# Score tiles on TensorE: two for the maximum, then two for the exponential, in place of one and one

## The diff under test

Each step is cut into two halves. In a half TensorE issues both score tiles for the maximum and then both for the exponential. The instructions, their tiles and their waits are the same, and so is the place of the middle and of the end of a step. VectorE, ScalarE, GpSimd and the DMA queues keep their order.

```diff
                 for s in range(STEPS):
-                    for j in range(4):
-                        if not last or s + LEAD < STEPS:
-                            score_a(b, s + LEAD, j)
-                        score_b(b, s, j, first)
-                        if j == 1:
+                    for half in range(2):
+                        for j in (2 * half, 2 * half + 1):
+                            if not last or s + LEAD < STEPS:
+                                score_a(b, s + LEAD, j)
+                        for j in (2 * half, 2 * half + 1):
+                            score_b(b, s, j, first)
+                        if half == 0:
                             middle(s)
                             if not (first and s == 0):
                                 values(b, s - 1, first)
```

## The program it belongs to

```python
scores = jnp.einsum('bthd,bshd->bhts', wq, wk) / jnp.sqrt(jnp.float32(DH))
probs = jax.nn.softmax(scores, axis=-1)
attn = jnp.einsum('bhts,bshd->bthd', probs, wv)
...
x = x + _L0_xattn_ref(_layernorm(x, axis=-1), ctx_1024, ctx_1024, ...)
x = x + _L0_ffn_ref(_layernorm(x, axis=-1), ...)
```

## The kernel as it stood

| what | value |
|---|---|
| median of 3 runs | 1180.27 us (1171.4 to 1181.04) |
| span of the profiled execution | 1176.9 us |
| steps of the attention, first and last Bp tile | 53.0 to 717.8 us |
| PE busy in 300 to 400 us | 84.22 us, granted clock 0.91 |
| DVE busy in 300 to 400 us | 77.52 us |
| ACT busy in 300 to 400 us | 56.90 us |

### Its profile

One profiled execution on the slowest core, in us unless ns is written; L12 is line 12 of the kernel. 1 busy time (PEld: TensorE's weight loads), 2 busy tenths in 40 slices (PEclk: granted clock), 3 DMA queues, 4 the chain that ended last, 5 costly groups with the idle time before them and its releaser, 6 DMA issues.

```text
span 1176.9 us, 26746 instructions
## 1 busy us (share of the span) xinstructions
PE 1003.2 (85%) x8084; PEld 594.0 (50%) x8085; DVE 765.7 (65%) x1726; ACT 507.3 (43%) x965; POOL 460.6 (39%) x321
## 2 busy tenths in 40 slices
PE   5799998986985996997898976279999899999996
PEld 2133433422422422432332322079889899988995
DVE  2777788885786886786688675535455455554553
ACT  3266664663672672663564553122222222222221
POOL 5016254374265264354444455313233223322322
PEclk9599997997997997897897987589999999999999
DMA  4844653754354363453462613523444434435332
GB/s 139 178 123 121 196 154 84 220 138 135 111 158 123 121 163 98 138 159 87 128 172 65 200 61 115 192 41 45 116 113 77 85 49 116 86 75 116 46 52 36
DMA packets 118470, 136.31 MB, mean 116 GB/s; under 512 B 30960, under 2 KB 108912, under 8 KB 115344
## 3 DMA queue, kind: packets, MB, share of 16 engines
q1 hardware_dynamic: 100928, 99.62, 31.5%
q0 software_dynamic: 14064, 34.51, 12.8%
q10 hardware_dynamic: 3424, 1.60, 0.5%
HBM read 83.05 MB, written 52.37 MB: 115 GB/s over the span
## 4 chain that ended last, share of the span: by engine, by line
PE 67%; DVE 12%; issue 9%; DMA 7%; ACT 3%; POOL 1%; SPq 0%; DVEq 0%; POOLq 0%; ACTq 0%
PE PV L1319 14%; PE A L1306 13%; PE PV L1179 10%; PE A L1158 9%; PE Bp L1167 7%; PE M L1077 4%; DVE mx L738 3%; DMA meta_in<-rows_d 3%; PE M L1113 3%; PE M L1085 1%; DVE rt L786 1%; PE M L1127 1%; PE M L1097 1%; DMA out_rows<-pvs,meta_id 1%; ACT pT L622 1%
## 5 line engine op out<-in xcount | busy, mean ns | idle before, releaser
L738 DVE TENSOR_REDUCE mx<-A 128x1 f32<-128x512 f32 x512 | 336.1, 685 | 147.8 <-PE A L1158 106.8
L622 ACT ACTIVATE pT<-Bp 128x512 f32<-128x512 f32 x512 | 285.6, 597 | 256.8 <-PE Bp L1167 254.8
L1158 PE MATMUL A<-kst,qst 96*128 96x512 bf16 x512 | 216.8, 424 | 91.4 <-DVE mx L738 79.8
L483 POOL DMA_INDIRECT out_rows<-pvs,meta_id x68 | 113.8, 1674 | 287.7 <-DVE pvs L1041 275.2
L1167 PE MATMUL Bp<-qst,kst 98*128 98x512 bf16 x512 | 209.9, 412 | 7.0 <-DMA qst<-mneg 3.0
L1158 PEld LDWEIGHTS A<-kst,qst 96*128 96x128 bf16 x512 | 50.6, 99 | 308.6 <-DVE mx L738 235.7
L1319 PE MATMUL PV<-whl,xnT 128*128 128x256 f16 x1632 | 191.0, 274 | 11.9 <-DVE xnT L1034 11.9
L1306 PE MATMUL A<-xT,whl 128*128 128x128 f16 x3264 | 195.4, 220 | 3.2 <-DVE xT L1024 1.8
L683 ACT ACTIVATE xt<-A 128x512 f32<-128x512 f32 x136 | 81.2, 597 | 267.4 <-DVE xnT L1034 248.4
L1306 PEld LDWEIGHTS A<-xT,whl 128*128 128x128 f16 x3264 | 189.4, 99 | 6.1 <-issue 3.6
L1319 PEld LDWEIGHTS PV<-whl,xnT 128*128 128x128 f16 x1632 | 157.3, 98 | 31.1 <-DVE xnT L1034 13.4
(11 more groups left out here) (151 smaller groups left out, 972.1 us busy)
## 6 DMA issues: line engine op xcount, KB each, us to landing
wst<-in_w SPq DMA_DIRECT2D x16, 1024.0 KB, 7.3
wsp<-wsh SPq DMA_DIRECT2D x16, 1024.0 KB, 5.0
whl<-wsp POOLq DMA_DIRECT2D x8, 2048.0 KB, 9.1
xrow<-rows_d SPq DMA_DIRECT2D x71, 128.0 KB
scr_k<-parts SPq DMA_DIRECT2D x48, 128.0 KB
kst<-scr_k SPq DMA_DIRECT2D x32, 192.0 KB, 5.0
scr_q<-parts SPq DMA_DIRECT2D x48, 128.0 KB
qst<-scr_q SPq DMA_DIRECT2D x32, 192.0 KB, 3.0
```

The lines of the kernel that those rows point to most:

```text
L483: pool.indirect_dma_start(out, bass.IndirectOffsetOnAxis(meta_id[:, 0:1], axis=0), ys, None, compute_op=ALU.add).then_inc(S["scat"], 16)
L622: nc.scalar.activation(pT[:, s % 2, j, :], Bp[:, j % 2, :], ACT.Exp).then_inc(S["exp"], 1)
L738: v.tensor_reduce(mx[:, (h // 4) % 2, h % 4, j:j + 1], A[:, j % 2, :], AX.X, ALU.max).then_inc(S["red"], 1)
L1158: mm(A[:, j % 2, :], qst[0:KS, g, h % 4, P * j:P * j + P], kst[0:KS, g, h % 4, :], start=True, stop=True).then_inc(S["a_done"], 1)
```

## Forecast, written ahead of the run

In the attention no engine was the limit alone; VectorE and TensorE took turns. Lost slots of 6 to 15 us net stood against a 2 us gain; likeliest was 1180 + 10 = 1190 us, range 1177 to 1204.

## Measured

Change in run time: +1.4%.

The change makes the kernel slower: 1195.70 us in the median (1186.71 to 1198.77) against 1177.91 us (1171.40 to 1181.04) for the kernel before, a ratio of 1.0144 with a 95% interval of 1.0093 to 1.0195. The profiled execution has a span of 1193.7 us against 1176.9 us.

What follows compares the result with a forecast made beforehand.

Steps and rivals of the forecast that it cites:

- the main mechanism: In a half of the attention where VectorE is late, no Bp tile fills TensorE's gap between A tiles: 0.22 us later.
- the lost slots: Of some 256 halves a fifth to a third end 0.22 us later: 11 to 18 us, 6 to 15 us net.
- the term for the exponentials: On TensorE, a Bp tile waiting for an exponential no longer holds back the next A tile: 2 us gain, at most 21.2.
- what is hidden: Part of the 11 to 18 us is hidden behind VectorE's small work, leaving 6 to 15 us net.
- the forecast's 0.69 us: In a half where VectorE is late, the second A tile must start one maximum, 0.69 us, after the first.
- the forecast's step that nothing changes where nothing waits: In attention halves without waits, four tiles still take the same four slots of 0.22 us, so nothing changes.
- The way to the other side: If the 21 us of TensorE's waits for the exponential held back VectorE, nearly all return: near 1165 us.

## Review

### Why the prediction was right

The forecast was 1190 us, slower by 10 us, in a range of 1177 to 1204 us. The measured time is 1195.7 us, slower by 17.8 us. The direction and the main mechanism were right, and the lost slots came out at about the size forecast; the term for the exponentials had the wrong sign, and that is the largest part found of what the forecast was short by.

**The main cause.** A tiles feed VectorE's maximum, Bp tiles ScalarE's exponential; a batch has 16 steps of two halves. TensorE works its queue in order, and in a half both Bp tiles now stand behind the second A tile. This costs in two ways. The first is the one forecast: while TensorE waits for VectorE's maximum before the second A tile, the Bp tile that used to fill that wait is not issued, and the half ends one tile, 0.21 to 0.22 us, later. It is read directly at step 12 of a batch, in a pair of runs in which GpSimd's long operations were made short: the second A tile started 0.70 us after the first in both orders, and the next half began 2.24 us after the first A tile in the old order and 2.45 us in the new. In the first batch, ten steps are longer by 0.21 or 0.22 us each. The second way is that ScalarE gets its tiles later, and it was forecast as a gain (below). With GpSimd's operations short the two together cost 10.2 us in batches 1 to 6 outside steps 0 and 1.

**How often a slot is lost.** The forecast put it at 50 to 80 halves, 11 to 18 us before what is hidden and 6 to 15 us after. In that pair of runs, steps 0 and 1 left aside, 53 halves are longer by 0.15 to 0.27 us, 11.3 us in all, and in each the second A tile came late. Of these 53, 12 (in steps 10 and 13 of batches 1 to 6) grow as much when only the second half of a step has the new order, so they belong to the exponentials; the other 41, an estimated 8.7 us, are fewer than forecast but inside its 6 to 15 us. Late A tiles are more frequent than that, and in the kernel before they cannot be counted: in the old order the second A tile stood behind a Bp tile and could not start before 0.44 us; a wait that ended in that time was hidden, and it shows only when the filler is gone. (In the lines read beforehand it comes 0.60 us after the first; the forecast's 0.69 us is the length of one maximum, and its sum does not use it.) After the change the second A tile came more than 0.26 us after the first in 104 of 244 halves, 66 of them first halves. That some of these would be hidden was right: with the new order in the first half alone, step 9 has its second A tile 0.60 us after the first and is no longer than before.

**The term with the wrong sign.** The prediction gave a later Bp tile no cost on ScalarE's side, and counted 2 us of gain because a Bp tile that waits for an exponential no longer holds back an A tile. TensorE's wait for the exponentials grew from 21.2 to 37.3 us instead; with the new order in the second half alone it was 60.0 us, in the first half alone 19.6 us. In the second half of a step the delayed Bp tile delays the exponentials and the copies on ScalarE behind them, and at the next step TensorE needs the PSUM bank they read, or the copy itself: the second Bp tile of step 9 started 1.60 us into the step in place of 1.08 us when only the second half had the new order. This needs no late A tile: in the second half of step 9 the second A tile waited for nothing, the first Bp tile still came 0.44 us after the first A tile in place of 0.22 us, and step 10 was 0.22 us longer. So the forecast's step that nothing changes where nothing waits failed as well. ScalarE is idle for more than half of the time (507.3 us busy in 1176.9), but not there. With GpSimd's operations short, batches 1 to 6 lost 5.0 us by the first half alone and 5.5 us by the second alone, and 10.2 us by both outside steps 0 and 1: about half of this loss comes by the second half, most of it by the term that was counted as a gain (step 7's 0.17 us, some 1 us of the 5.5, is a late second A tile again). From a gain of 2 us to a loss of some 4.5 us is a swing of an estimated 6.5 us, where the forecast was short by 7.8 us.

**What was not the cause.** With the long GpSimd operations in place the new order in the first half alone cost nothing (ratio 0.999, 0.9957 to 1.0023), which taken alone speaks against the main cause. VectorE's routing operations in steps 12 to 14 last until a long GpSimd operation ends, 7.9 us in most batches, and where each falls depends on the order; those steps took 1.5 us less with the first half alone and 5.3 us more with the full change. With GpSimd's operations short the full change still cost 19.8 us (1131.86 after 1112.03; 14.9 us of attention in the two traces), and the first half alone 5.0 us in batches 1 to 6, so this meeting masks the loss and does not make it. TensorE's clock did not make these losses either: in steps 2 to 11 and 15 of batches 1 to 6 the granted clock was 1.00 in both orders, and with GpSimd's operations short in steps 12 to 14 too. Halving the maximum's width did not decide between the theories: it was to take TensorE's wait away, and the second A tile was still late in 74 halves, and the new order cost 23.4 us there.

**The way to the other side.** A time near 1165 us, had the waits for the exponential been what held VectorE back, did not come; those waits grew.

**What stays open.** In the two traces the attention is 19.5 us longer. Of this, batches 1 to 6 have 6.6 us in steps 2 to 11 and 15, 5.3 us in steps 12 to 14 and 3.3 us in steps 0 and 1; the first batch has 2.1 us and the last 2.2 us. With GpSimd's operations short, steps 12 to 14 lost 3.6 us, by the order alone. With the long operations TensorE's granted clock stood at its lower level (1.2 GHz) for 64.9 us of those steps before and 71.7 us after, and for 58.0 us with the new order in the first half alone, where they were shorter by 1.5 us; what the clock and what the meeting with GpSimd make of the rest was not separated. In steps 0 and 1 the loop turns over, single batches of one run differ by over 1 us, and the time at the lower level is 41.0 us before and 47.8 us after; how much of the 3.3 us is lost slots was not separated. The last batch's 2.2 us was not followed up.

### What to carry to other kernels

Where an in-order queue alternates between two chains, one chain's instruction fills the other's wait; before like ones are put together, ask at each wait what stands behind it, and count the waits that the filler hides, which the trace does not show as waits. An engine's average idle time says nothing about slack at one step: follow the delayed result to the next place where its buffer is needed. And if part of a change comes out free, look for another stall in the same steps that can shift by as much, and run the comparison again without it.

### What the runs showed of the hardware

**VectorE held by GpSimd.** VectorE's routing operation on 128x32 elements had a median of 3.60 us in the kernel before (L796) and of 0.18 us once GpSimd's two operations worked on 64 columns in place of 2048; the whole kernel then took 1112.03 us against 1171.36, without most of the work on the weights' lower halves and with the granted clock of steps 12 to 14 of batch 4 at 1.00 in place of 0.76. The Trainium skill, "SBUF — State Buffer", section "SBUF: two separate sides", says that VectorE and GpSimd share a port pair under an exclusive lock held for a whole instruction, and that a VectorE operation with two SBUF inputs meets it against a GpSimd operation that reads SBUF. The trace agrees: the held operation in batch 4, with two SBUF inputs, ended at 448.66 us, GpSimd's at 448.62 us, while the maximum, which has one input in PSUM, never took over 693 ns in the kernel before.

**The granted clock behind a stall.** In steps 2 to 11 of batch 4 of the kernel before TensorE was busy 45.20 of 45.99 us and its granted clock was 1.00, the 2.4 GHz level. In steps 12 to 14, where it stands behind VectorE's held operations, it was busy 15.71 of 21.33 us and the granted clock was 0.76, in part at the 1.2 GHz level. With GpSimd's operations short it was busy 12.14 of 12.82 us in the same steps, at 1.00.

**The loop's turn.** VectorE in the kernel before, at the turn from batch 4 to 5:

```profile
470.74 2.08 DVE L738 TENSOR_REDUCE mx<-A 128x1 f32<-128x512 f32 x3 [8.73 <-issue]
```

VectorE stood for 8.73 us with nothing to wait for that the profile shows; at the four turns it was 8.7 to 9.9 us. Step 0 takes 11.9 to 13.0 us in batches 3 to 6, which follow a turn of the loop, and 3.14 us in batches 1, 2 and 7. Both orders have it: the four turns' stops take 38.0 us in all before and 38.7 us after, so they make at most 0.7 us of the 3.3 us that steps 0 and 1 lose.
